# Wider expert blocks, with the low weight halves of one stage moved from GpSimd to VectorE

**Profiler page.** How to read it: one execution, slowest core, us unless ns; L and a number is a source line. 1 busy time by engine, 2 the same in 40 slices (tenths; PEclk the granted TensorE clock), 3 DMA queues, 4 the chain that set the end, 5 groups by cost and what they waited for, 6 DMA issues and landing times.

```text
span 3558.7 us, 51738 instructions
## 1 busy us (share of the span) xinstructions
PE 3047.4 (86%) x15012; PEld 2518.4 (71%) x15012; DVE 2490.3 (70%) x4135; ACT 1678.6 (47%) x3046; POOL 1361.6 (38%) x996
## 2 busy tenths in 40 slices
PE   5677446766999999899999988999999999999993
PEld 4565435555888887778888876777777777777762
DVE  4799989997888788346555532665666666666696
ACT  3344223333555555235555542555555555555562
POOL 4454233442443434333333332433334333333355
PEclk9899668878999999999999998999999999999997
DMA  5200120002111111520100025666666666666686
GB/s 203 88 15 22 35 84 9 11 11 95 45 52 47 52 45 57 199 71 25 33 24 28 24 74 214 250 238 219 245 235 251 240 252 231 235 243 244 239 315 248
DMA packets 100386, 467.24 MB, mean 131 GB/s; under 512 B 11280, under 2 KB 18448, under 8 KB 73872
## 3 DMA queue, kind: packets, MB, share of 16 engines
q1 hardware_dynamic: 86480, 423.45, 32.9%
q0 software_dynamic: 6848, 29.36, 2.2%
q10 hardware_dynamic: 6912, 12.59, 1.0%
HBM read 394.58 MB, written 70.78 MB: 131 GB/s over the span
## 4 chain that ended last, share of the span: by engine, by line
PE 51%; DVE 27%; issue 14%; ACT 2%; DMA 2%; POOL 2%; DVEq 1%; SPq 0%; POOLq 0%; ACTq 0%
PE banks L551 16%; PE banks L553 16%; PE banks L552 15%; DVE wgu_lo L1210 7%; DVE acc L1321 6%; DVE m L1179 2%; PE banks L1886 2%; DVE acc L1187 2%; DVE PT_lo L1420 1%; PE banks L1977 1%; DVE turned L1309 1%; DVE probs L1403 1%; DVE hf L1500 1%; DVE scaled L1307 1%; DVE hT_lo L1504 1%
## 5 line engine op out<-in xcount | busy, mean ns | idle before, releaser
L1714 POOL TENSOR_TENSOR wdn_lo<-we,wdn_hi 128x1024 fp32r<-128x1024 f32 x189 | 495.5, 2622 | 810.5 <-ACT wdn_hi L1014 810.5
L1210 DVE TENSOR_TENSOR wgu_lo<-we,wgu_hi 128x1024 fp32r<-128x1024 f32 x378 | 644.5, 1745 | 46.2 <-ACT wgu_hi L1006 35.5
L1657 POOL TENSOR_SCALAR probs<-probs,rinv 128x128 f32<-128x128 f32 (+6 forms) x224 | 349.7, 1568 | 693.5 <-DVE rinv L1409 693.5
L1006 ACT ACTIVATE wgu_hi<-we 128x1024 fp32r<-128x1024 f32 x374 | 374.6, 1056 | 0.0
L992 ACT ACTIVATE sg<-banks 128x256 f32<-128x256 f32 x273 | 105.1, 385 | 532.2 <-PE banks L553 532.2
L1500 DVE TENSOR_TENSOR hf<-banks,sg 128x256 f32<-128x256 f32 x273 | 114.2, 418 | 311.5 <-ACT sg L992 295.6
L551 PE MATMUL banks<-wgu_hi,xeT_even_hi 128*128 128x512 f32 x728 | 291.9, 401 | 34.9 <-issue 15.0
L1403 DVE CUSTOM_DVE_ANT_0 probs<-banks,acc 128x128 f32<-128x128 f32 (+7 forms) x256 | 192.1, 751 | 175.5 <-PE banks L553 175.2
L1321 DVE SCALAR_TENSOR_TENSOR acc<-relu,iw,acc 128x256 f32<-128x256 f32 (+6 forms) x224 | 297.8, 1385 | 9.1 <-ACT relu L850 7.1
L553 PE MATMUL banks<-wgu_hi,xeT_even_lo 128*128 128x512 f32 x728 | 288.2, 396 | 0.0
L552 PE MATMUL banks<-wgu_lo,xeT_even_hi 128*128 128x512 f32 x728 | 287.4, 395 | 0.0
(11 more groups left out here) (287 smaller groups left out, 8464.2 us busy)
## 6 DMA issues: line engine op xcount, KB each, us to landing
we<-in_we SPq DMA_DIRECT2D x189, 1536.0 KB, 7.4
oT_d<-oT SPq DMA_DIRECT2D x64, 256.0 KB, 2.1
oT_raw<-oT_d SPq DMA_DIRECT2D x32, 512.0 KB, 3.3
wh_raw<-in_wh SPq DMA_DIRECT2D x32, 320.0 KB, 2.9
xs_d<-zero SPq DMA_DIRECT2D x13, 768.0 KB, 9.5
ys_d<-ye SPq DMA_DIRECT2D x39, 256.0 KB, 5.0
ow_raw<-in_ow SPq DMA_DIRECT2D x32, 256.0 KB, 3.5
xe_even<-xs_d SPq DMA_DIRECT2D x26, 256.0 KB, 6.0
```

Of the source, the lines that this page charges most:

```text
L1006: act.activation(wgu[0][:, chunk % 2, half, :], we[:, r, half * UP_HALF:half * UP_HALF + UP_HALF], ACT.Copy).then_inc(wguhi_ok.sem, wguhi_ ...
L1210: dve.tensor_tensor(wgu[1][:, q, half, :], we[:, r, half * UP_HALF:half * UP_HALF + UP_HALF], plain(wgu[0][:, q, half, :]), ALU.subtract). ...
L1657: pool.tensor_scalar(a, a, rinv[:, i:i + 1], None, ALU.mult).then_inc(p_norm.sem, p_norm.step)
L1714: pool.tensor_tensor(wdn[1][:, slot, :], we[:, chunk % NRING, 2 * UP_HALF:], plain(wdn[0][:, slot, :]), ALU.subtract).then_inc(wdnlo_ok.se ...
```

**Old kernel.**

| what | before |
|---|---|
| median of 3 runs | 3562.39 us |
| the profiled execution's own time | 3560.91 us |
| its span | 3558.7 us |
| PE busy, of the span | 3047.4 us (86%) |
| DVE busy | 2490.3 us (70%) |
| ACT busy | 1678.6 us (47%) |
| POOL busy | 1361.6 us (38%) |
| loads of `we` | 189, 1536 KB each |
| PE, DVE, POOL busy from 2400 to 2800 us | 381.67, 260.61, 148.44 us |
| PE, DVE, POOL busy from 3400 to 3440 us (small blocks only) | 36.83, 40.00, 20.90 us |

**Task.**

```python
topk_w, topk_idx = jax.lax.top_k(router_probs, TOP_K)          # 2 of 8
topk_w = topk_w / jnp.sum(topk_w, axis=-1, keepdims=True)
idx_flat = topk_idx.reshape(-1)
sort_idx = jnp.argsort(idx_flat)
x_rep_sort = jnp.take(x_flat, sort_idx // TOP_K, axis=0)
...
h = jax.lax.ragged_dot(x_rep_sort, w1, group_sizes)
h = jax.nn.silu(h) * jax.lax.ragged_dot(x_rep_sort, w3, group_sizes)
out_sort = jax.lax.ragged_dot(h, w2, group_sizes)
```

**Change tried.** There are 15 big blocks and 9 small ones, in the order BSBBSBBS three times; each block still goes through 7 chunks, so 24 x 7 = 168 chunks are loaded. The number of tiles and of units stays. `wdn_lo` is written by VectorE, behind `wgu_lo` in its list. GpSimd issues the result stores, the rows of a big block come in one load, the second tile of the block after a big one is turned two units after the first, the result banks alternate by tile, and the stage is written out with no loop.

```diff
-NBIG = 12
+NBIG = 15
...
-    kinds = ["big", "small"] * NBIG + ["small"] * (NSMALL - NBIG)
+    for n, kind in enumerate("BSBBSBBS" * 3):
...
-        if n == first + (6 if width == 2 else 1 + 2 * t):
+            if n == first + (6 + 2 * t if width == 2 else 1 + 2 * t):
...
-def down_bank(block, t):
+def down_bank(tile):
+
+    return 5 + tile % 2
...
-                    sp.wait_ge(ye_ok.sem, ye_ok.at(n))
-                    sp.dma_start(ys_rows[at_row], ye[:, slot, :]).then_inc(ye_out[slot].sem, ye_out[slot].step)
...
+            def down_lo(chunk):
+                slot = chunk % NDOWN
+                dve.wait_ge(wdnhi_ok.sem, wdnhi_ok.at(chunk))
+                dve.tensor_tensor(wdn[1][:, slot, :], we[:, chunk % NRING, 2 * UP_HALF:], plain(wdn[0][:, slot, :]), ALU.subtract).then_inc(wdnlo_ok.sem, wdnlo_ok.step)
+
+            def moe_step(n):
                 if n + 1 < len(MOE_UNITS):
-                    inner(k, n + 1)
-                inner_lo(k, n)
+                    inner(n + 1)
+                inner_lo(n)
...
                 if split_at(n) is not None:
-                    up_lo(k, split_at(n))
+                    up_lo(split_at(n))
+                if down_split_at(n) is not None:
+                    down_lo(down_split_at(n))
                 if MOE_UNITS[n][1] == KC - 1:
-                    rows_out(k, n)
+                    rows_out(n)
...
-            with dve.Fori(0, BODIES - 1) as k:
-                for n in range(BODY_UNITS):
-                    moe_step(k, n)
-            for n in range(BODY_UNITS * (BODIES - 1), len(MOE_UNITS)):
-                moe_step(0, n)
+            for n in range(len(MOE_UNITS)):
+                moe_step(n)
...
-                pool.wait_ge(wdnhi_ok.sem, wdnhi_ok.at(chunk + k * NDOWN))
-                pool.tensor_tensor(wdn[1][:, slot, :], we[:, chunk % NRING, 2 * UP_HALF:], plain(wdn[0][:, slot, :]), ALU.subtract).then_inc(wdnlo_ok.sem, wdnlo_ok.step)
...
+            for tile in range(UNITS):
+                pool.wait_ge(ye_ok.sem, ye_ok.at(tile))
+                pool.dma_start(ys_rows[tile_row(tile)], ye[:, tile % 2, :]).then_inc(ye_out[tile % 2].sem, ye_out[tile % 2].step)
```

More of the change, by code:

```diff
@@ L105, in block_table @@
 def block_table():
-    kinds = ["big", "small"] * NBIG + ["small"] * (NSMALL - NBIG)
-    units, blocks, tiles, of_kind = [], [], 0, {"big": 0, "small": 0}
-    for n, kind in enumerate(kinds):
-        width = 2 if kind == "big" else 1
+    units, blocks, tiles, of_kind = [], [], 0, {"B": 0, "S": 0}
+    for n, kind in enumerate("BSBBSBBS" * 3):
+        width = 2 if kind == "B" else 1
         first = len(units)
@@ L114, in block_table @@
                 units.append((n, c, t))
-        row = of_kind[kind] * BLK if kind == "big" else NBIG * BLK + of_kind[kind] * P
-        blocks.append((kind, width, first, tiles, row, of_kind[kind]))
+        slot = of_kind[kind] + (0 if kind == "B" else NBIG)
+        row = of_kind[kind] * BLK if kind == "B" else NBIG * BLK + of_kind[kind] * P
+        blocks.append((slot, width, first, tiles, row))
         of_kind[kind] += 1
         tiles += width
+    assert of_kind == {"B": NBIG, "S": NSMALL}
     return units, blocks
 MOE_UNITS, MOE_BLOCKS = block_table()
[L123 to L126, removed]
 def unit_chunk(n):
@@ L138, in unit_tile, with tile_row @@
     return MOE_BLOCKS[block][3] + t
+def tile_row(tile):
+    for _, width, _, first, row in MOE_BLOCKS:
+        if first <= tile < first + width:
+            return row // P + tile - first
 def closes_chunk(n):
@@ L144, in closes_chunk @@
     return t == MOE_BLOCKS[block][1] - 1
-def last_unit(block, t):
-    _, width, first, _, _, _ = MOE_BLOCKS[block]
-    return first + (KC - 1) * width + t
 def rows_turned_at(n):
     block = MOE_UNITS[n][0]
[L156 to L159, removed]
-        if n == first + (6 if width == 2 else 1 + 2 * t):
-            return block + 1, t
+    _, width, first, _, _ = MOE_BLOCKS[block]
+    if block + 1 < NBLK:
+        for t in range(MOE_BLOCKS[block + 1][1]):
+            if n == first + (6 + 2 * t if width == 2 else 1 + 2 * t):
+                return block + 1, t
     return None
@@ L371, in build @@
         cursor[0] = BATCH
-        xe = [place("xe_even", [P, 2, D]), place("xe_odd", [P, 1, D])]
+        xe = [place("xe_even", [P, 2, D]), place("xe_odd", [P, 2, D])]
         we = place("we", [P, NRING, 2 * KD * MC + 2 * D])
@@ L376, in build @@
         cursor[0] = REGION
[L377 removed]
+        xeT = [pair("xeT_even", [P, 2, KD, P]), pair("xeT_odd", [P, 2, KD, P])]
         wdn = pair("wdn", [P, NDOWN, 2 * D])
@@ L408, in build @@
         ys_rows = ys_d.rearrange("(n p) d -> n p d", p=P)
+        xs_pairs = xs_d[0:NBIG * BLK, :].rearrange("(n t p) d -> n p t d", t=2, p=P)
         x_t = io["x"].rearrange("b (t p) d -> (b t) p d", p=P)
@@ L435, in build @@
         part_in = [dma_ev(f"part_in{j}", "sp") for j in range(NMIX)]
-        ye_out = [dma_ev(f"ye_out{j}", "sp", 1) for j in range(2)]
+        ye_out = [dma_ev(f"ye_out{j}", "pool") for j in range(2)]
         wa_hi_ok = ev("wa_hi_ok", "act")
@@ L493, in build @@
         h_ok = ev("h_ok", "dve", 3)
-        ye_ok = ev("ye_ok", "dve", 3)
+        ye_ok = ev("ye_ok", "dve", 1)
         mix_ok = ev("mix_ok", "dve")
@@ L511, in build @@
         row_sc = [dma_ev(f"row_sc{j}", "pool") for j in range(2)]
-        wdnlo_ok = ev("wdnlo_ok", "pool", NRING)
+        wdnlo_ok = ev("wdnlo_ok", "dve", NRING)
         kept_in = dma_ev("kept_in", "pool")
@@ L584, in first_weights @@
                 sp.dma_start(wh_raw[:], io["wh"][0]).then_inc(wh_in.sem, wh_in.step)
[L586 to L592, removed]
@@ L594, in chunk_load, with expert_of @@
-            def chunk_load(k, block, c, expert):
+            def expert_of(block):
+                slot = MOE_BLOCKS[block][0]
+                return sp.value_load(owner[0:1, slot:slot + 1], min_val=0, max_val=NE - 1)
+            def chunk_load(block, c, expert):
                 chunk = block * KC + c
-                r, n = chunk % NRING, chunk + k * BODY_CHUNKS
-                sp.wait_ge(wdnlo_ok.sem, wdnlo_ok.at(n, NRING))
-                sp.wait_ge(wgulo_ok.sem, wgulo_ok.at(n * 2 + 1, 2 * NRING))
+                r = chunk % NRING
+                if chunk >= NRING:
+                    sp.wait_ge(wdnlo_ok.sem, wdnlo_ok.at(chunk, NRING))
+                    sp.wait_ge(wgulo_ok.sem, wgulo_ok.at(chunk * 2 + 1, 2 * NRING))
@@ L624, in block_loads, with rows_load @@
[L624 to L632, removed]
+            def rows_load(block):
+                _, width, _, tile, row = MOE_BLOCKS[block]
+                if block >= 2:
+                    sp.wait_ge(xeT_full.sem, xeT_full.at(MOE_BLOCKS[block - 1][3] - 1))
+                there = xs_pairs[row // BLK] if width == 2 else xs_rows[row // P].unsqueeze(1)
+                sp.dma_start(xe[block % 2][:, 0:width, :], there).then_inc(xe_in[block % 2].sem, xe_in[block % 2].step)
@@ L721, in _ @@
                 if b == B - 1:
-                    expert = expert_of(0, 0)
-                    rows_load(0, 0)
-                    rows_load(0, 1)
+                    expert = expert_of(0)
+                    rows_load(0)
+                    rows_load(1)
                     for c in range(NRING):
-                        chunk_load(0, 0, c, expert)
+                        chunk_load(0, c, expert)
                 if b < B - 1:
@@ L730, in _ @@
                 barrier(sp, 5 + 2 * b)
[L732 to L743, removed]
+            for c in range(NRING, KC):
+                chunk_load(0, c, expert)
+            for block in range(1, NBLK):
+                expert = expert_of(block)
+                for c in range(KC):
+                    if c == 0 and block + 1 < NBLK:
+                        rows_load(block + 1)
+                    chunk_load(block, c, expert)
             barrier(sp, 8)
@@ L981, in _, with rows_hi, gate @@
                 barrier(act, 5 + 2 * b)
-            def rows_hi(k, block, t):
-                act.wait_ge(xeT_full.sem, xeT_full.at(MOE_BLOCKS[block][3] + t + k * BODY_TILES))
+            def rows_hi(block, t):
+                act.wait_ge(xeT_full.sem, xeT_full.at(MOE_BLOCKS[block][3] + t))
                 act.activation(xeT[block % 2][0][:, t], banks[:, 7, :].rearrange("p (c t) -> p c t", c=KD), ACT.Copy).then_inc(xehi_ok.sem, xehi_ok.step)
-            def gate(k, n):
-                at = n + k * BODY_UNITS
+            def gate(n):
+                at = n
                 act.wait_ge(gu_half.sem, gu_half.at(at * 2 + 1))
@@ L992, in gate, with inner_hi @@
                 act.activation(sg[:, n % 2, :], banks[:, n % 3, 0:MC], ACT.Silu).then_inc(silu_ok.sem, silu_ok.step)
-            def inner_hi(k, n):
-                at = n + k * BODY_UNITS
+            def inner_hi(n):
+                at = n
                 act.wait_ge(hT_full.sem, hT_full.at(at))
@@ L998, in inner_hi, with up_hi @@
```

(158 more changed lines are left out.)

10 lines of the change are left out of this document (1 added, 9 removed).

**Forecast.** The prediction took TensorE to bound the expert stage, with about 75 us lost to waits over a floor near 1202 us. Giving 10 to 15 us back, it summed 3562 - 62 = 3500 us, range 3482 to 3528.

**Effect.** Run time went down by 2.2%.

The changed kernel takes 3482.73 us (median of 4 runs, 3478.64 to 3484.26), the kernel before 3562.24 us beside it (3558.58 to 3566.07). The ratio is 0.9775, with a 95% interval of 0.9758 to 0.9792: faster by 79.5 us, 2.2%. The profiled execution's span went from 3558.7 to 3480.8 us, by 77.9 us.

A forecast was written before the change was run, and what follows sets the result against it.

The forecast's parts named there:

- TensorE bounds the stage, at 4.33 us a step and half a microsecond a row tile, about 1202 us in all.: Expert stage: 273 steps without waits take 1182 us, turning 39 row tiles about 20 us, so the floor is near 1202 us.
- GpSimd's subtraction holds VectorE's, and TensorE waits behind it.: Expert stage: wgu_lo averages 1.69 us while GpSimd does wdn_lo, delaying TensorE; without that it should fall to about 1.2 us.
- VectorE's total falls although it gets the work of GpSimd.: VectorE: 168 wdn_lo add 202 us, but wgu_lo shrinks from 644.5 us to 403 us.
- All of the loss is waits for low halves, and the loop's end costs a few microseconds at most.: Expert stage: about 75 us lost to waits, which come from low halves; the loop's end costs a few microseconds at most.
- 10 to 15 us go back to small blocks and to the start of the stage.: Of the 75 us, 10 to 15 us are given back; a small-block unit costs VectorE about 4.4 us, just what TensorE needs.
- No two small blocks are neighbours, which helps.: Block order: big blocks, now 15, leave VectorE slack, and no two small blocks are neighbours; no separate size given.
- the 21 chunks not loaded: Chunk loads: the 21 chunks no longer loaded save little directly, as the loads are hidden.
- The stores leave through GpSimd well off the path.: Result stores: issued by GpSimd, they were claimed to lie well off the path; no separate size given.

**Why the prediction was right, and where a step of it was not.**

The main cause of the measured 79.5 us is that GpSimd no longer subtracts while VectorE does. Moved to VectorE alone, with the blocks, the loop and the stores of before, the subtraction brings the kernel to 3488.85 us from 3562.92, 74 us. The second cause is the loop that was written out: alone it brings it to 3532.15 us from 3557.12, 25 us. Both together, and nothing else of the change, give 3474.39 us. The two gains add up to more than the whole because a turn of the loop costs less once the subtraction is moved: writing the loop out then shortens the stage by 18.1 us (1209.80 to 1191.73) and not by 29.0, TensorE stands 10.8 us at four turns instead of 20.4, and behind one of the four it keeps a granted clock of 1.00. Why the turns are shorter is open.

- *TensorE bounds the stage, at 4.33 us a step and half a microsecond a row tile, about 1202 us in all.* Right in kind, and 7 us too high: the changed stage takes 1194.84 us for 272 steps, 4.39 us each, and the trace lists no wait of TensorE from 2240 to 3380 us. From the first inner product to the last there are 272 steps and not 273, and what is left over 272 x 4.33 us is 17 us for the row tiles and not 20.
- *GpSimd's subtraction holds VectorE's, and TensorE waits behind it.* Right, and shown: a spare subtraction on GpSimd, whose result nobody reads, put 53 us on the changed kernel and stretched VectorE's `wdn_lo` from 1.22 to 2.23 us in the mean. The kernel before has a `wgu_lo` that ends 1.09 us behind the GpSimd operation it met, about its own length. The Trainium skill, page "SBUF — State Buffer", section "SBUF: two separate sides", calls the pair of ports that the two engines share "an exclusive lock, not a bandwidth split", taken also by a VectorE operation with two SBUF inputs against a GpSimd operation that reads SBUF; the trace agrees, as the subtractions with both inputs in SBUF went to 3.44 us and those with one input in PSUM stayed at 0.41 us.
- *VectorE's total falls although it gets the work of GpSimd.* Right: on the changed page `wgu_lo` and `wdn_lo` together took 395.9 + 204.7 = 600.6 us, `wgu_lo` alone 644.5 us before; the prediction had 403 + 202.
- *All of the loss is waits for low halves, and the loop's end costs a few microseconds at most.* This step failed. The loop's four turns were about a third of the stage's loss: 20.4 us of standing and some 7 us at half the clock, read from the trace before, and 29.0 us of the stage measured by writing it out alone. The rows that the prediction read (2400 to 2800 us) had "issue 4.5" beside `wgu_lo` and `hf`, VectorE's inner product, a single wait of 4.50 us, and the 5.4 us put down to `hf` there were a turn too. It was luck that the sum did not suffer: the prediction gave the whole loss to the subtraction, and the change happens to write the loop out as well. With the subtraction moved and the loop kept, 18.1 us of the loss stay.
- *10 to 15 us go back to small blocks and to the start of the stage.* This term was mis-sized: nothing came back. It was worked out from 4.4 us of VectorE in a unit of a small block, the sum of durations; on the changed trace such steps, with no idle time of VectorE between them, follow each other at 4.06 us, since operations of VectorE begin before the record of the one ahead ends (1.14 us from start to start at a duration of 1.22). That left VectorE slack against 4.33 us. Besides, the floor was 7 us too high, and the stage before was taken 2.5 us too short, as the row read as its last inner product was the last but one; some 5 us lost around the stage go the other way. Together they put the time at the low end of the range of 3482 to 3528 us, 0.7 us inside it, and not at 3500.
- *No two small blocks are neighbours, which helps.* Not needed: with the old order and its three small blocks in a row, the subtraction moved and the loop written out, TensorE waits for nothing. While GpSimd subtracts, the block table is worth 19.6 us (3533.35 us with the old blocks against 3513.77 with the new, in the changed kernel with the subtraction on GpSimd); once it doesn't, nothing that these runs can measure (the stage takes 1191.73 us with the old blocks and 1194.84 with the new), and the 21 chunks not loaded were hidden as forecast.
- *The stores leave through GpSimd well off the path.* Right for all but the last: from the copy of the last tile to the first gather behind it, it is 3428.92 - 3421.57 = 7.35 us now and was 3507.34 - 3504.30 = 3.04 us. The end of the stage lost 4.3 us by it: all four kernels with stores by SyncE show 3.04 or 3.05 us here, all four with stores by GpSimd 7.35 to 7.37. The store itself is issued 0.3 us later and lands in 2.3 us from its issue instead of 2.0; the rest passes between its landing and the gather, and what GpSimd does then no run shows.

These are the rows of VectorE behind the 4.06 us, from the timeline of the changed kernel (a small block; 3405.57 - 3401.51):

```profile
3401.51 0.42 DVE L1455 TENSOR_TENSOR hf<-banks,sg 128x256 f32<-128x256 f32 x1
3401.84 0.41 DVE L1459 TENSOR_TENSOR hT_lo<-banks,hT_hi 128x256 fp32r<-128x256 f32 x1
3402.17 2.35 DVE L1165 TENSOR_TENSOR wgu_lo<-we,wgu_hi 128x1024 fp32r<-128x1024 f32 x2
3404.44 1.22 DVE L1472 TENSOR_TENSOR wdn_lo<-we,wdn_hi 128x1024 fp32r<-128x1024 f32 x1
3405.57 0.42 DVE L1455 TENSOR_TENSOR hf<-banks,sg 128x256 f32<-128x256 f32 x1
```

And these are the rows behind the last point, from the timeline of the changed kernel and then of the kernel before:

```profile
3421.57 0.69 DVE L1467 COPY ye<-banks 128x512 f32<-128x512 f32 x1 [1.91 <-PE banks L541]
3422.56 0.54 POOL L1676 DMA_DIRECT2D ys_d<-ye  x1 [24.20 <-DVE ye L1467]
...
3428.92 1.05 POOL L1686 DMA_INDIRECT g_a<-ys_d,slots  x1 [5.83 <-POOLq L534]
```

```profile
3504.30 0.69 DVE L1511 COPY ye<-banks 128x512 f32<-128x512 f32 x1 [1.91 <-PE banks L553]
3505.02 0.35 SPq L622 DMA_DIRECT2D ys_d<-ye  x1
3507.34 1.09 POOL L1728 DMA_INDIRECT g_a<-ys_d,slots  x1 [11.88 <-SPq L546]
```

**What to carry to other kernels.**

Before elementwise work with both inputs in SBUF is shared out between GpSimd and VectorE, look at the spread of VectorE's durations and not at their mean: a minimum of 1.2 us and a maximum of 3.4 us for one shape says that VectorE is held. Then compare its total with and without the share of the other engine: here it was 644.5 us for 378 subtractions while GpSimd helped, and 600.6 us for all 504 once it didn't. Where a stage has a floor, list every wait above it, and look at each longest one by itself: "issue" at the turn of a loop was 15 us in the list, and the stage was 29 us shorter without the turns, with the slow clock behind them gone as well. A change of several parts is worth splitting: two of the parts here had all of the gain, and one, the store by GpSimd, gave 4.3 us of it back.

**What the runs showed of the hardware that was not expected.**

A turn of a loop with 42 units in its body stopped TensorE for 4.5 to 6.0 us and VectorE for 3.6 to 4.4 us, in the main as "issue", with nothing in the profile that they waited for; with the subtraction moved alone it was 2.3 to 3.0 us and 3.5 to 4.4 us. In those microseconds the queues that bring instructions were at work, as the view of the DMA queues of the kernel before shows for 2417 to 2423 us (packets, MB, share of 16 engines):

```profile
q14 instruction: 2, 0.02, 1.0%
q8 instruction: 1, 0.02, 1.0%
```

They bring packets within the body too, but fewer, 10 in the 170 us from 2430 to 2600 us. With the loop written out they brought 70 from 2240 to 3380 us, and no matmul waited for anything but `wgu_lo` there.

The Trainium skill, page "Runtime: NRT & Kernel Launch", section "Instruction fetch mechanics", says that a branch to code outside the window that is held forces a fetch of it before execution goes on. The trace agrees as far as these packets go; that the fetch is what the engines waited for was only argued, and no run here took it away by itself.
